# Three PSUM banks for the attention logits, one for the side products, and a new order of the side work

## The diff under test

Logits product k goes to one of the banks 0, 1 and 7 in place of 0 and 1, and waits for exponential k-3 in place of k-2 (the first of all is number 0; the signal counts from 1). Side products inside the attention all go to bank 6. Events are put after any quarter step, where before nearly all stood after odd ones, and FIRST, AHEAD, PERIOD, TAIL, BANK and BANK_FREED are written anew. The norms of L1 and L2, the gelu and the last turn with its store work in halves of 512 positions with a signal each, and the products that read them wait for their half. The turned image between the two down filters is stored channel by channel, so that VectorE writes without a stride in one turn and reads with one in the next.

```diff
 AHEAD = {
-    0: ("av1z.1",), 1: ("y0b.1",), 2: ("q1a.0", "q1ax.0", "q1b.0", "q1bx.0",), 5: ("k1a.0", "k1ax.0", "v0a.0", "v0ax.0",), 7: ("joinf.0", "v0b.0", "v0bx.0",),
-    8: ("rowmaxf.0", "y0t.1", "k1b.0", "k1bx.0",), 9: ("v1a.0", "v1ax.0", "wr0a.1"),
+    0: ("y0b.1", "av1.1", "y0t.1", "av1x.1", "av1y.1", "av1z.1"), 1: ("q1a.0", "q1ax.0"), 3: ("q1b.0", "q1bx.0"),
+    6: ("k1a.0", "k1ax.0"), 7: ("v0a.0", "joinf.0", "v0ax.0", "rowmaxf.0"), 8: ("v0b.0", "v0bx.0"), 9: ("v1a.0",),
 }
...
 PERIOD = (
     {
...
-        65: ("norm1a.1", "raw1.0"), 71: ("sum1.0", "norm1b.1"), 73: ("q0a.1", "q0ax.1", "diva1.0"), 75: ("q0b.1", "q0bx.1",),
-        79: ("k0a.1", "k0ax.1",), 83: ("k0b.1", "k0bx.1",), 85: ("v0a.1", "v0ax.1",), 87: ("join3.0", "v0b.1", "v0bx.1",),
...
+        71: ("norm1b.1", "diva1.0", "divb1.0", "divc1.0", "sum1.0", "divd1.0"), 74: ("q0a.1", "q0ax.1"),
+        75: ("q0b.1", "q0bx.1"), 77: ("k0a.1",), 79: ("k0ax.1",), 82: ("k0b.1", "k0bx.1"), 85: ("v0a.1", "v0ax.1"),
+        86: ("bias.0",), 87: ("join3.0", "v0b.1"), 90: ("v0bx.1",), 92: ("rowmax3.0",), 93: ("q1a.1",),
...
 TAIL = (
...
-    "stats3b.1", "hu13.0", "norm3a.1", "norm3b.1", "hd11.0", "wd1.0", "z0a.1", "z0ax.1", "gelu.1", "z0b.1", "z0bx.1", "zt0.1", "z1a.1", "z1ax.1",
-    "z1b.1", "z1bx.1", "wu00.1", "wu01.1", "hu00.1", "zt1.1", "hu01.1", "hu02.1", "hu03.1", "wu10.1", "wu11.1", "hd00.1",
...
+    "stats3b.1", "hu13.0", "norm3a.1", "norm3b.1", "hd10.0", "hd11.0", "z0a.1", "z0ax.1", "z0b.1", "z0bx.1", "gelu.1",
+    "z1a.1", "zt0.1", "z1ax.1", "wd1.0", "z1b.1", "z1bx.1", "wu00.1", "wu01.1", "zt1.1", "hu00.1", "hu01.1", "hu02.1",
...
-        xn1_ok = signal("xn1_ok", 2)
+        xn1_ok = [signal(f"xn1_ok{hf}", CT) for hf in range(2)]
...
+        LOGIT_BANKS = (0, 1, 7)
...
+        def logit_bank(b, k):
+            return LOGIT_BANKS[(b * STEPS * Q4 + k) % 3]
...
             def store(i, ct):
-                sp.wait_ge(o3_ok.sem, o3_ok(i, ct + 1))
-                sp.dma_start(out[i, ct * P:(ct + 1) * P, :], o3[i][:, ct, :]).then_inc(stored.sem, 16)
+                for part in range(2):
+                    at = slice(part * HALF, (part + 1) * HALF)
+                    sp.wait_ge(o3_ok.sem, o3_ok(i, 2 * ct + part + 1))
+                    sp.dma_start(out[i, ct * P:(ct + 1) * P, at], o3[i][:, ct, at]).then_inc(stored.sem, 16)
...
-                    dve.transpose(d1[i][:, p, g * HALF:(g + 1) * HALF].rearrange("p (h c) -> p c h", h=H),
+                    dve.transpose(d1[i][:, p, g * HALF:(g + 1) * HALF].rearrange("p (c h) -> p c h", h=H),
                                   ps[:, bank + g, :].rearrange("p (c w) -> p c w", w=W)).then_inc(d1_ok.sem, 1)
...
-                dve.transpose(o3[i][:, ct, :].rearrange("p (h w) -> p h w", w=W),
-                              both(bank).rearrange("p (a h c) -> p h a c", a=2, h=H)).then_inc(o3_ok.sem, 1)
+                turned = both(bank).rearrange("p (a c h) -> p h a c", a=2, h=H)
+                for part in range(2):
+                    rows = slice(part * H // 2, (part + 1) * H // 2)
+                    dve.transpose(o3[i][:, ct, :].rearrange("p (h w) -> p h w", w=W)[:, rows, :], turned[:, rows, :, :])\
+                        .then_inc(o3_ok.sem, 1)
...
-                act.activation(prob[:, at % PROBS, h, :], ps[:, k % 2, :], ACT.Exp).then_inc(p_ok.sem, 1)
+                act.activation(prob[:, at % PROBS, h, :], ps[:, logit_bank(b, k), :], ACT.Exp).then_inc(p_ok.sem, 1)
...
-                for ct in range(0 if n + i == 1 else 1, CT):
-                    act.activation(dst[:, ct, :], src[:, ct, :], ACT.Identity, scale=ga[:, n, ct:ct + 1],
-                                   bias=gb[:, n, ct:ct + 1]).then_inc(ok.sem, 1)
+                for hf, at in enumerate((slice(0, HALF), slice(HALF, N))):
+                    for ct in range(0 if n + i == 1 else 1, CT):
+                        act.activation(dst[:, ct, at], src[:, ct, at], ACT.Identity, scale=ga[:, n, ct:ct + 1],
+                                       bias=gb[:, n, ct:ct + 1]).then_inc(ok[hf].sem, 1)
...
-                    for ct in range(CT):
-                        act.activation(o2[i][:, ct, :], o2[i][:, ct, :], ACT.Gelu, bias=gb[:, 2, ct:ct + 1],
-                                       scale=ga[:, 2, ct:ct + 1]).then_inc(g2_ok.sem, 1)
+                    for at in (slice(0, HALF), slice(HALF, N)):
+                        for ct in range(CT):
+                            act.activation(o2[i][:, ct, at], o2[i][:, ct, at], ACT.Gelu, bias=gb[:, 2, ct:ct + 1],
+                                           scale=ga[:, 2, ct:ct + 1]).then_inc(g2_ok.sem, 1)
...
-                if k >= 2:
-                    pe.wait_ge(p_ok.sem, p_ok(b, k - 1))
-                elif b:
-                    pe.wait_ge(p_ok.sem, p_ok(b - 1, STEPS * Q4 + k - 1))
+                if b or k >= 3:
+                    pe.wait_ge(p_ok.sem, p_ok(b, k - 2))
...
-                pe.matmul(ps[:, k % 2, :], ks[0:STACK + 1, (u // 2) * Q4 + head, s * P:(s + 1) * P],
+                pe.matmul(ps[:, logit_bank(b, k), :], ks[0:STACK + 1, (u // 2) * Q4 + head, s * P:(s + 1) * P],
                           qs[0:STACK + 1, u, head, :], start=True, stop=True).then_inc(s_mm.sem, 1)
...
             def z_product(i, ct, hf, piece, bank):
-                if ct == 0 and hf == 0 and piece == 0:
-                    pe.wait_ge(g2_ok.sem, g2_ok(i, 2))
+                if ct == 0 and piece == 0:
+                    pe.wait_ge(g2_ok.sem, g2_ok(i, CT * (hf + 1)))
```

More of the change, by code:

```diff
@@ L399, in chain_kernel @@
         x2_ok = signal("x2_ok", 4)
-        xn2_ok = signal("xn2_ok", 2)
+        xn2_ok = [signal(f"xn2_ok{hf}", CT) for hf in range(2)]
         ones2 = signal("ones2", 1)
@@ L424, in chain_kernel @@
         o2_ok = signal("o2_ok", 4)
-        g2_ok = signal("g2_ok", 2)
+        g2_ok = signal("g2_ok", 2 * CT)
         z_mm = signal("z_mm", 2 * CT)
@@ L435, in chain_kernel @@
         wd_mm = signal("wd_mm", 2)
-        o3_ok = signal("o3_ok", 2)
-        stored = signal("stored", 2, 16)
+        o3_ok = signal("o3_ok", 2 * CT)
+        stored = signal("stored", 2 * CT, 16)
         early = [(vec, vectors), (ident, consts["ident"])]
@@ L813, in apply_norm @@
             def apply_norm(n, dst, src, ok):
-                dve.tensor_scalar(dst[:, 0, :], src[:, 0, :], ga[:, n, 0:1], gb[:, n, 0:1],
-                                  ALU.mult, ALU.add).then_inc(ok.sem, 1)
+                for hf, at in enumerate((slice(0, HALF), slice(HALF, N))):
+                    dve.tensor_scalar(dst[:, 0, at], src[:, 0, at], ga[:, n, 0:1], gb[:, n, 0:1],
+                                      ALU.mult, ALU.add).then_inc(ok[hf].sem, 1)
             def turn(j, m):
@@ L1379, in _ @@
             BANK_FREED = {
-                "l0qa.1": [(l0_sb, 0, 1)], "l0qb.1": [(l0_sb, 0, 2)], "av0.0": [(l0_sb, 0, 3)],
+                "corr1.0": [(l0_sb, 0, 1)], "l0qb.1": [(l0_sb, 0, 2)], "av0.0": [(l0_sb, 0, 3)],
                 "l0ka.1": [(l0_sb, 0, 4)], "av1.0": [(l0_sb, 0, 5)], "l0kb.1": [(l0_sb, 0, 6)],
-                "wr0a.0": [(sub0, 0, 1)], "wr0b.0": [(sub0, 0, 2)], "wr1a.0": [(l0_sb, 1, 1)],
-                "wr1b.0": [(l0_sb, 1, 2)], "l0va.1": [(l0_sb, 1, 3)], "l0vb.1": [(y0_ok, 0, 1)],
@@ L1384, in _ @@
-                "norm1a.0": [(y0_ok, 0, 2)], "corr0.1": [(l0_sb, 1, 4)], "corr1.1": [(res0, 0, 1)],
-                "q0a.0": [(res0, 0, 2)], "k0a.0": [(sub0, 1, 2)], "k0b.0": [(lo1_ok, 0, 1)],
-                "q0b.0": [(lo1_ok, 0, 2)], "av0.1": [(lo1_ok, 0, 3)], "av1.1": [(lo1_ok, 0, 4)],
-                "q1a.0": [(y0_ok, 1, 1)], "q1b.0": [(y0_ok, 1, 2)], "k1a.0": [(lo1_ok, 0, 5)],
-                "v0a.0": [(lo1_ok, 0, 6)], "v0b.0": [(v1_ok, 0, 1)], "rowmaxf.0": [(lo1_ok, 0, 7)],
-                "k1b.0": [(v1_ok, 0, 2)], "v1a.0": [(row_ok, 0, 0)], "wr0a.1": [(lo1_ok, 0, 8)],
@@ L1390, in _ @@
-                "rowmax0.0": [(v1_ok, 0, 3)], "wr0b.1": [(res0, 1, 1)], "rowmax1.0": [(row_ok, 0, 1)],
-                "wr1a.1": [(res0, 1, 2)], "sum0.0": [(row_ok, 0, 2)], "wr1b.1": [(res0, 1, 3)],
-                "v1b.0": [(res0, 1, 4)], "rowmax2.0": [(v1_ok, 0, 4)], "norm1a.1": [(row_ok, 0, 3)],
-                "sum1.0": [(att_ok, 0, 1)], "q0a.1": [(gn_v[0], 1, 6)], "q0b.1": [(lo1_ok, 1, 1)],
-                "k0a.1": [(lo1_ok, 1, 2)], "k0b.1": [(lo1_ok, 1, 3)], "v0a.1": [(lo1_ok, 1, 4)],
@@ L1395, in _ @@
-                "v0b.1": [(v1_ok, 1, 1)], "rowmax3.0": [(v1_ok, 1, 2)], "sum2.0": [(row_ok, 0, 4)],
-                "q1a.1": [(att_ok, 0, 2)], "bias.0": [(lo1_ok, 1, 5)], "rowmax0.1": [(bias_ok, 0, 1)],
-                "q1b.1": [(row_ok, 1, 1)], "proj0a.0": [(att_ok, 0, 3)], "k1a.1": [(lo1_ok, 1, 6)],
-                "sum3.0": [(x2_ok, 0, 1)], "k1b.1": [(lo1_ok, 1, 7)], "proj1a.0": [(att_ok, 0, 4)],
-                "proj0b.0": [(lo1_ok, 1, 8)], "proj1b.0": [(x2_ok, 0, 2)], "rowmax1.1": [(x2_ok, 0, 3)],
@@ L1400, in _ @@
```

(87 more changed lines are left out.)

## The program it belongs to

```python
# x: (16, 256, 32, 32) f32; four layers in a row
def L0(x):   # row attention inside each channel: 128 channels, 32x32 scores
    Q, K, V = conv1x1(x, Wq), conv1x1(x, Wk), conv1x1(x, Wv)       # 128 of 256 channels
    y = softmax(einsum('gik,gjk->gij', Q, K)) @ V
    return batchnorm(conv1x1(y, Wr)) + x
def L1(x):   # 8 heads of 32 channels over 1024 positions
    xn = group_norm(x, 32 groups)
    q, k, v = split(w_qkv @ xn)
    weight = softmax(einsum('bct,bcs->bts', q * s, k * s))         # 1024 x 1024 a head
    return x + w_proj @ einsum('bts,bcs->bct', weight, v)
def L2(x):   # linear attention over 256 channels
    xn = group_norm(x, 16 groups)
    k, v = split(kv_w @ xn + kv_b)
    q, k = softmax(k, channels) * C ** -0.5, softmax(k, positions)
    out = einsum('bde,bdn->ben', einsum('bdn,ben->bde', k, v), q)
    return xn + out_w @ gelu(group_norm(out, 16 groups)) + out_b
def L3(x):   # 12 taps: up by 2 in width, in height, leaky relu, down in height, in width
    return down(leaky_relu(up(x + bias)) * sqrt(2))
```

## Where the time went without the edit

| what | before |
|---|---|
| time, median of 3 runs | 496.55 us (496.44 to 508.66) |
| profiled execution: its own time | 496.4 us |
| its span on the slowest core | 494.6 us (cores 492.4 to 494.6) |
| TensorE busy (matmul) | 463.1 us, 94% |
| VectorE busy | 328.9 us, 66% |
| ScalarE busy | 232.7 us, 47% |
| GpSimd busy | 247.4 us, 50% |
| mean granted TensorE clock by core | 0.961 to 0.968 |
| first and last logits product (line 1312) | 96.8 us, 385.6 us |

### One profiled run, no edit

One profiled execution on the slowest core, in us unless ns is written; L12 is line 12 of the kernel. 1 busy time (PEld: TensorE's weight loads), 2 busy tenths in 40 slices (PEclk: granted clock), 3 DMA queues, 4 the chain that ended last, 5 costly groups with the idle time before them and its releaser, 6 DMA issues.

```text
span 494.6 us, 7840 instructions; the slowest of 8 cores (492.4 to 494.6 us)
## 1 busy us (share of the span) xinstructions
PE 463.1 (94%) x3101; PEld 237.0 (48%) x3101; DVE 328.9 (66%) x570; ACT 232.7 (47%) x409; POOL 247.4 (50%) x127
## 2 busy tenths in 40 slices
PE   6989888999999999999999999999999999997893
PEld 2544554744445434635545655445455344772330
DVE  0457845987788866767777857878312599834684
ACT  1211211354445665565554655667875504574141
POOL 6000032087829969759769569689599100000000
PEclk9979787999999999999999999999999999999798
DMA  5900065540000005500315000000000000100102
GB/s 124 269 12 2 3 139 139 136 101 0 1 2 2 1 0 126 132 1 1 89 41 129 1 1 1 3 0 3 0 1 0 2 0 2 42 1 0 42 1 85
DMA packets 10260, 20.20 MB, mean 41 GB/s; under 512 B 2480, under 2 KB 3504, under 8 KB 10224
## 3 DMA queue, kind: packets, MB, share of 16 engines
q1 hardware_dynamic: 9120, 17.65, 13.9%
q0 software_dynamic: 528, 1.18, 0.9%
q10 hardware_dynamic: 576, 0.87, 0.9%
HBM read 4.95 MB, written 2.10 MB: 14 GB/s over the span
## 4 chain that ended last, share of the span: by engine, by line
PE 72%; DVE 10%; issue 10%; SPq 2%; DMA 2%; ACT 2%; POOLq 0%; POOL 0%; ACTq 0%; DVEq 0%
PE ps L1288 16%; PE ps L1312 15%; PE ps L1361 14%; PE ps L1336 11%; PE ps L1282 6%; DVE mxh L880 2%; DMA stream<-in_x 2%; PE ps L1608 2%; SPq L548 1%; PE ps L1563 1%; PE ps L1492 1%; PE ps L1371 1%; PE ps L1374 1%; DVE k L1014 1%; ACT xn L1190 1%
## 5 line engine op out<-in xcount | busy, mean ns | idle before, releaser
L666 POOL TENSOR_TENSOR acc<-acc,prob 128x1024 f32<-128x1024 f32 x81 | 190.0, 2372 | 4.5 <-ACT prob L1137 2.8
L880 DVE TENSOR_REDUCE mxh<-ps 128x1 f32<-128x512 f32 x256 | 161.0, 682 | 41.9 <-PE ps L1336 41.4
L1137 ACT ACTIVATE prob<-ps 128x512 f32<-128x512 f32 x256 | 140.2, 595 | 91.4 <-PE ps L1312 89.4
L1312 PE MATMUL ps<-qs,ks 97*128 97x512 f32 x256 | 117.7, 471 | 0.0
L1336 PE MATMUL ps<-ks,qs 96*128 96x512 f32 x256 | 102.9, 418 | 0.9
L1312 PEld LDWEIGHTS ps<-qs,ks 97*128 97x128 f32 x256 | 47.6, 188 | 70.9 <-ACT prob L1137 52.0
L1361 PE MATMUL ps<-prob,vo 128*32 128x512 f32 x512 | 74.9, 604 | 0.8 <-ACT prob L1137 0.8
L659 POOL TENSOR_TENSOR acc<-prob 128x1024 f32<-128x1024 f32 x16 | 37.8, 2375 | 68.8 <-ACT prob L1137 47.4
L675 POOL TENSOR_TENSOR rstd<-gve,minus_half 128x2 f32<-128x2 f32 x6 | 4.2, 698 | 116.1 <-DVE gve L789 116.1
L1336 PEld LDWEIGHTS ps<-ks,qs 96*128 96x128 f32 x256 | 48.9, 193 | 19.6 <-DVE mxh L880 10.3
L1288 PE MATMUL ps<-xn,wqk 128*128 128x512 f32 x64 | 33.7, 659 | 3.3 <-DVE lo L870 2.8
(11 more groups left out here) (153 smaller groups left out, 504.4 us busy)
## 6 DMA issues: line engine op xcount, KB each, us to landing
ks<-hi SPq DMA_DIRECT2D x28, 128.0 KB, 2.3
qs<-hi SPq DMA_DIRECT2D x24, 128.0 KB, 2.3
stream<-in_x SPq DMA_DIRECT2D x4, 512.0 KB, 8.3
out<-xn SPq DMA_DIRECT2D x4, 512.0 KB, 2.6
ks<-lo SPq DMA_DIRECT2D x14, 128.0 KB, 2.3
qs<-lo SPq DMA_DIRECT2D x12, 128.0 KB, 2.4
wqk<-in_wqk SPq DMA_DIRECT2D x1, 512.0 KB, 7.9
wkv<-in_wkv SPq DMA_DIRECT2D x1, 512.0 KB, 8.3
```

The costliest lines, as they stand in the source:

```text
L666: pool.tensor_tensor(acc[:, total, :], acc[:, total, :], prob[:, now, heads, :], ALU.add)\
L880: dve.tensor_reduce(mxh[:, k, e:e + 1], ps[:, max_bank(b, at), :], AX_X, ALU.max, negate=True).then_inc(max_ok.sem, 1)
L1137: act.activation(prob[:, at % PROBS, h, :], ps[:, k % 2, :], ACT.Exp).then_inc(p_ok.sem, 1)
L1312: pe.matmul(ps[:, k % 2, :], ks[0:STACK + 1, (u // 2) * Q4 + head, s * P:(s + 1) * P], qs[0:STACK + 1, u, head, :], start=True, stop=True) ...
```

## Timing with the edit

The edit cost 1.0% of the run time.

The kernel became slower by 1.0%: the ratio of its time to that of the kernel before is 1.010, with a 95% interval from 1.0067 to 1.0132. I had forecast 487.6 us, faster, in a range from 481 to 494 us. Core 1 after has a span of 496.8 us at a granted clock of 0.967, and is compared with core 1 of before (494.6 us, 0.964).

What follows compares the result with a forecast made beforehand. TensorE, working in one order, was taken to set the attention, with VectorE's reductions limiting the gain. The sum was 496.55 - 5 + 1 - 2 - 0.8 - 0.7 - 1.5 = 487.6 us, range 481 to 494 us.

Steps and rivals of the forecast that it cites:

- the third logits bank: In the attention: logits no longer wait for the exponential before; 7.7 us counted, 5 us kept because VectorE's reductions limit it.
- the single side bank and the new places: In the attention: one bank for side products and moved events were to give back perhaps 1 us.
- the end 3.5 us shorter: Behind the attention: 2 us from gelu and z product, 0.8 us from unstrided turns, 0.7 us from halved last turn and store.
- My way to a slower kernel: Side bank not emptied in time: some 20 products lose 0.7 us each, 14 us; slower by over 2% had chance 0.03.
- 0.24 us: In the attention: TensorE time lost around a logits product at each of about 28 step boundaries without a lengthy side product.
- the halved norms and the reordered start: Norms in halves and the new order of the start were to take off 1.5 us.
- the gelu by halves: In the tail: gelu in halves, and the product waiting for VectorE put behind z, were to take off 2 us.
- The four last turns: At the end: written without a stride, 0.7 us each against 3.55 us for all four, 0.8 us less.
- The halved last turn and store: At the very end: last turn and store in halves were to give 0.7 us.

## Looking back

### Why the prediction was wrong

I had forecast 487.6 us, a gain of 9 us; the kernel became 1.0% slower (ratio 1.010). My forecast counted the attention 4 us shorter (5 us for the third logits bank, less 1 us for the single side bank and the new places), the start 1.5 us shorter and the end 3.5 us shorter.

**The main cause: one side bank ahead of the attention.** I applied the price of one side bank, some 1 us, to the attention alone, and counted the start of the kernel as a gain. But the change sends the side products ahead of the first logits to one bank as well, where a second one lies unused, as the third logits bank is not wanted before the third logits product. The q and k products stand there one behind the other with nothing between, so each waits 1.56 to 1.62 us for the evictions of the one before, by ScalarE (0.69 us) and VectorE (0.75 us). The first logits came at 103.4 us in place of 96.8 us on core 1, and as late as 108.3 us on core 4. With two banks put back for these products alone, the changed kernel's first logits came at 98.8 us on core 1 and its ratio to the kernel before went from 1.010 to 0.9957 (0.9934 to 0.998), so the slowdown is this one assignment. The reverse holds as well: that assignment alone, made in the kernel before, took it to a ratio of 1.0379 (on core 1, 17.5 us ahead of the attention and 3.0 us behind it). The Trainium skill says in "Perfetto Trace Analysis", section "Matmuls", that independent matmul groups should rotate through different PSUM banks, so that the eviction of one overlaps the matmuls of the next. The traces here agree: 16 matmuls of q and k took 8.81 us in one block with two banks, and ran from 57.08 to 71.5 us in four groups with one.

This bank is about half of the miss, not all of it. At a ratio of 0.9957 the kernel would take 0.9957 x 496.55 = 494.4 us, still just outside my range. On core 1, with the two banks back, the start is 3.5 us and the attention 4.1 us longer than I had forecast, and the end 0.2 us. The attention's part is work moved into it from the start and the end, which should have come back there (see below); net of that, most of what is left is the start.

**The step that failed first: "the single side bank and the new places give back perhaps 1 us".** It had no row behind it, and it was applied only inside the attention. At the old places one side bank inside the attention, with the normalisation joined as it must be, made it longer by 10.9 us (288.8 to 299.7 us); 4.6 us of waits for the normalised output to leave the bank show in the trace with three logits banks at these places. My way to a slower kernel, some 20 products at 0.7 us each, named the right mechanism with the wrong place and size: it is some 1.6 us a product, and the slowdown came from ahead of the attention, in a region I had not looked at.

**The gain of the third logits bank was real, and spent.** I had 5 us for it. (The timeline gives 0.14 and 0.11 us lost around a logits product, together 0.25 us, where I wrote 0.24 us; that changes little.) With the new places, going from three banks to two lengthens the attention from 288.8 to 303.0 us, 14.2 us; at the old places it was worth 6.2 us. The wait that I read in the rows, of a logits product for the exponential before, did fall, from 92 times to 47. The length of the attention did not fall, because it paid twice: for the one side bank, and for an estimated 4.8 us of products moved into it from the start and the end (eight matmuls at 0.44 us and eleven at 0.11 us). With these taken off, the side bank and the new places cost 303.0 - 288.8 - 4.8 = 9.4 us where I had 1 us, against 14.2 us where I had 5 us, and the two together win 4.8 us where I had 4 us. That this sum came out is luck: both terms were too small, by 9 and by 8 us. With three logits banks the attention is 293.5 - 288.8 = 4.7 us shorter at the new places than at the old ones, although it carries these 4.8 us; with two it is 3.3 us longer (303.0 against 299.7 us).

**"For the halved norms and the reordered start I allow 1.5 us" had the wrong sign.** With the two banks back, the first logits of core 1 came 2.0 us later than before (on the eight cores at 96.6 to 98.8 us, before at 93.7 to 96.8 us), with an estimated 3 us fewer products ahead of them, so the order costs the start some 5 us of its own. The block of q and k waits 3.21 us for its normalised input where it waited 0.18 us, with the second image's products that used to stand just ahead of it now done earlier. That these moves and nothing else cost the 5 us is read from the trace, not tried. The halved norm helps by nothing that can be seen against it; it was not tried alone either.

**The end came out near the forecast.** Behind the last logits product the kernel took 104.6 us in place of 109.0 us. Of these 4.4 us, 1.8 us are the projection product moved forward into the attention, no gain in themselves. From the moment at which the norm's factors are ready and the gelu starts, the kernel took 34.36 us in place of 37.44 us, 3.1 us less where I had 3.5 us. For the gelu by halves, with the product that had stood before the z product (the output product behind the gelu) put among its matmuls, I had 2 us: z starts 1.66 us after the gelu's start in place of 3.94 us, and the first product of the next layer 9.92 us after it in place of 11.78 us, which is 1.9 us. The four last turns, which now write without a stride, took 2.59 us in place of 3.55 us, 1.0 us won where I had 0.8 us. The halved last turn and store gave nothing: from the start of the last product to the end of the span it was 5.5 us before (489.08 to 494.6 us) and is 5.6 us after (491.21 to 496.8 us), where I had 0.7 us. The first product of the next layer in the kernel before, core 1:

```profile
468.94 1.99 PE L1597 MATMUL ps<-t,up_w 64*128 64x512 f32 x8
```

The timeline of the kernel after, core 1, shows these steps:

```profile
462.44 2.93 ACT L1289 ACTIVATE qe<-qe,gb,ga 128x512 f32<-128x512 f32 x4 [2.41 <-DVE gb L834]
464.10 1.10 PE L1318 MATMUL ps<-qe,wo 128*128 128x512 f32 x2 [0.66 <-ACT qe L1289]
...
472.36 1.99 PE L1630 MATMUL ps<-t,up_w 64*128 64x512 f32 x8
...
488.48 2.59 DVE L1039 STREAM_TRANSPOSE k<-ps 128x512 f32<-128x512 f32 x4 [0.76 <-PE ps L1651]
491.21 1.09 PE L1661 MATMUL ps<-k,dn_m 64*32 64x512 f32 x16 [1.55 <-DVE k L1039]
492.40 1.31 DVE L1047 STREAM_TRANSPOSE xn<-ps 128x512 f32<-128x512 f32 x2 [1.33 <-PE ps L1661]
```

**What stays open.** Which of the new places inside the attention wins the 4.7 us, and what the start would give with its old order and the rest of the change, was not tried. Nor is it known why the same assignment cost core 1 more than core 2.

### What to carry to other kernels

When a change takes a buffer from one stage for another, look at every stage that used it, and first at those where its users stand back to back: the loss there was 1.56 to 1.62 us, the whole eviction chain, for each product. A bank that is promised to a later loop is free until that loop first writes it; with the start left on two banks, the same change was a gain of 0.4%. Read the distance of two starts, not the busy share: with two logits banks at the new places TensorE showed as busy for 295.08 of 303.3 us, and a third bank still took 14.2 us off. And when work is moved from one stage into another, take it off before you compare the stage with its forecast: here an attention of unchanged length held a gain of some 5 us.

### What the runs showed of the hardware

The same waits cost two cores of one program different amounts. In the kernel before with one side bank at the start, the first two groups of four matmuls of q and k took 3.75 and 3.78 us on core 1 and the next two 1.98 and 1.99 us: the two levels of 1.2 and 2.4 GHz. On core 2 the first took 2.67 us and the other three 1.98 us each, behind the same waits of 1.56 to 1.62 us. Core 1's granted clock was 0.73 and 0.66 in the stretches from 50 to 75 and 75 to 100 us, core 2's 0.88 and 0.78, and core 1 began its logits 8.0 us later (114.3 against 106.3 us). In the kernel before the eight cores lay within 3.1 us of each other. The slow level on core 1 was there before the first of the 1.6 us waits, so they did not start it; what did is not shown.

From 75 to 100 us the clock went with the work: cores 1 and 2 of the kernel before were busy for 22.72 and 22.67 of 25 us and were granted 0.89 and 0.93, and with one side bank they were busy for 19.11 and 19.56 us and were granted 0.66 and 0.78. From 50 to 75 us it did not: core 2 was granted 0.73 while busy for 22.94 us in the kernel before, and 0.88 while busy for 16.32 us with one side bank. The Trainium skill says in "Perfetto Trace Analysis", section "Matmul Optimizations", that the engine scales its power with utilization, so matmuls should run back to back in batches. The trace agrees with that from 75 to 100 us, and not from 50 to 75 us.

A 32x32 transpose of 128x512 elements on VectorE that reads PSUM and writes SBUF took 1017 ns in the mean of 16 when it wrote with a stride and 684 ns when it wrote in order (core 1). The later transpose, which now reads PSUM with a stride, lost little by it: 1.31 us in two halves against 1.25 us in one.
